# Rings of eight and sixteen, fills moved into the second attention, and softmax sums taken from the value product in the first attention

**Trace summary.** How to read it: one execution, slowest core, us unless ns; L and a number is a source line. 1 busy time by engine, 2 the same in 40 slices (tenths; PEclk the granted TensorE clock), 3 DMA queues, 4 the chain that set the end, 5 groups by cost and what they waited for, 6 DMA issues and landing times.

```text
span 2330.0 us, 92895 instructions
## 1 busy us (share of the span) xinstructions
PE 2108.4 (90%) x34792; PEld 1790.3 (77%) x34792; DVE 1737.7 (75%) x5975; ACT 1660.8 (71%) x3618; POOL 1552.6 (67%) x2524
## 2 busy tenths in 40 slices
PE   6999989994996999999999999999999999984665
PEld 4777767773995788888888888888888888873543
DVE  3878778774663688888888887888888888874568
ACT  3656656652773788988898888988898888873420
POOL 1555545553663568787888877887888878764566
PEclk9999999996997999999999999999999999997875
DMA  7243533211220002100000000000000000001257
GB/s 156 77 92 77 68 78 75 61 39 40 71 68 13 6 11 90 52 14 12 9 10 9 8 7 7 8 7 7 6 7 7 7 6 7 4 3 29 73 164 235
DMA packets 149993, 100.20 MB, mean 43 GB/s; under 512 B 48778, under 2 KB 131758, under 8 KB 149166
## 3 DMA queue, kind: packets, MB, share of 16 engines
q1 hardware_dynamic: 132910, 78.50, 13.6%
q0 software_dynamic: 16640, 15.76, 2.3%
HBM read 51.85 MB, written 56.80 MB: 47 GB/s over the span
## 4 chain that ended last, share of the span: by engine, by line
PE 78%; DVE 6%; DMA 5%; issue 4%; POOL 3%; ACT 1%; DVEq 1%; SPq 1%; POOLq 0%; ACTq 0%
PE pair L807 9%; PE core L854 6%; PE core L821 6%; PE pair L830 5%; PE bank L951 5%; PE bank L911 5%; PE bank L959 4%; PE pair L843 4%; PE core L654 4%; PE core L666 3%; PE pair L688 3%; PE pair L679 3%; PE bank L771 2%; PE pair L964 2%; PE core L785 2%
## 5 line engine op out<-in xcount | busy, mean ns | idle before, releaser
L1793 DVE TENSOR_REDUCE rdx<-core 128x16 f32<-128x1920 f32 (+1 forms) x128 | 284.7, 2224 | 97.1 <-PE core L821 97.1
L1333 POOL DMA_INDIRECT xs_d<-xpay,dest x256 | 278.4, 1087 | 85.3 <-issue 80.6
L1154 ACT ACTIVATE kbd<-core 128x1024 f32<-128x1024 f32 (+1 forms) x256 | 248.1, 1021 | 23.8 <-PE core L861 19.2
L1234 POOL TENSOR_SCALAR st_h<-st_h 128x1 f32<-128x1 f32 x192 | 44.8, 233 | 223.4 <-DVE st_h L1432 157.3
L821 PEld LDWEIGHTS core<-pTm,qT 32*128 32x128 f32 x4096 | 125.9, 186 | 56.9 <-issue 47.5
L1180 ACT ACT_TABLE_LOAD x128 | 164.2, 1283 | 2.2
L1134 ACT ACT_TABLE_LOAD x124 | 159.1, 1283 | 2.2
L1488 DVE TENSOR_REDUCE rdx<-core 128x8 f32<-128x960 f32 x128 | 142.3, 1153 | 24.1 <-PE core L654 23.2
L807 PE MATMUL pair<-zT,wq 128*128 128x128 f32 x1024 | 149.8, 290 | 1.8 <-ACT zT L1121 1.8
L821 PE MATMUL core<-pTm,qT 32*128 32x128 f32 (+1 forms) x4096 | 149.8, 283 | 0.4 <-ACT pTm L1159 0.4
L854 PE MATMUL core<-qT,pTm 32*128 32x128 f32 (+1 forms) x4096 | 149.1, 282 | 0.0
(11 more groups left out here) (267 smaller groups left out, 6809.4 us busy)
## 6 DMA issues: line engine op xcount, KB each, us to landing
c_d<-zeros SPq DMA_DIRECT2D x64, 256.0 KB
big<-c_d SPq DMA_DIRECT2D x64, 256.0 KB
big<-in_w SPq DMA_DIRECT2D x3, 2048.0 KB, 8.3
qT<-xs_d SPq DMA_DIRECT2D x72, 64.0 KB
vS<-xs_d SPq DMA_DIRECT2D x64, 65.0 KB, 1.8
xs_d<-zeros SPq DMA_DIRECT2D x8, 512.0 KB
yb<-y_d SPq DMA_DIRECT2D x64, 64.0 KB, 1.7
xs_d<-xpay,dest POOLq DMA_INDIRECT x256, 2.3
```

Source lines behind the costliest of these rows:

```text
L1154: af(pTb[0:u.T, 2 * k:2 * k + 2, :], core[0:u.T, 2 * k:2 * k + 2, :], ACT.Exp, scale=SCALE).then_inc(s_pexp, 1)
L1333: g_.indirect_dma_start(out=xs1_d, out_offset=bass.IndirectOffsetOnAxis(ap=dest[:, v.bs, k:k + 1], axis=0), in_=xpay[:, v.bs, k, :], in_of ...
L1793: v_.tensor_reduce(nm_part[0], core[:, :, 0:4 * T].rearrange("p g (c t) -> p g c t", c=4), AX.X, ALU.max, negate=True).then_inc(s_part, 1)
```

**Starting point.**

- time, median of 3 runs (lowest to highest): 2334.81 us (2334.54 to 2343.28)
- the profiled execution: its own time: 2331.75 us
- its span in the profile: 2330.0 us
- TensorE matmul busy: 2108.4 us, 90%
- VectorE busy: 1737.7 us, 75%
- ScalarE busy: 1660.8 us, 71%
- GpSimd busy: 1552.6 us, 67%

**Computes.**

```python
x = x + L0_xattn(layernorm(x), ctx)      # 64 batches, 128 tokens, 16 heads of 8; context 120 x 64
x = x + L0_ffn(layernorm(x))             # the best of 8 experts per token, 128 -> 512 -> 128
x = x + L1_xattn(layernorm(x), ctx)      # self attention, then cross attention, 16 heads of 32
x = x + L1_ffn(layernorm(x))             # 4 of 64 experts per token, 128 rows of room in each

def L0_xattn(x, z, Wq, Wkv, Wo):
    q, (k, v) = heads(x @ Wq.T), heads(z @ Wkv.T)
    attn = softmax(einsum('bqhd,bkhd->bhqk', q, k) * 8 ** -0.5)
    return einsum('bhqk,bkhd->bqhd', attn, v).reshape(B, xN, 128) @ Wo.T
```

**Modification.** First attention: the value buffer gets columns of ones beside each head's eight values, so that the value product yields the softmax sums too, in a result of 256 columns; the 16 matmuls for the sums go, the output projection becomes two matmuls that add up, and three operations of VectorE on this result are 256 columns wide. VectorE's drains become semaphore waits with other work in between, its order and those of TensorE, ScalarE and GpSimd change, and the ring of normalised rows grows from four to eight. The zero fills leave this stage: two go out in each second step of the first half of the second attention, and the last experts' weights are loaded after them in 16 pieces. The fill of the rows' memory is written in pieces of 2,080 bytes, pads with them, instead of 512 bytes with the pads apart. Second experts: sixteen buffers for loaded rows instead of eight, so a load waits for the scatter of the expert sixteen before; the ring of results stays at eight.

```diff
-        wqT0 = sb("wqT0", [P, P])
-        wkvT0 = sb("wkvT0", [LAT, 2 * P])
-        woT0 = sb("woT0", [P, P])
+        zeros4 = big[:, 0:512]
+        rows1_4 = big[:, 9760:9760 + 4 * (P + 2)]
+        rows1_i = rows1_4.bitcast(I32).rearrange("p (e c) -> p e c", c=P + 2)
+        wqT0 = big[:, 10368:10368 + P]
+        wkvT0 = big[0:LAT, 10496:10496 + 2 * P]
+        woT0 = big[:, 10752:10752 + 2 * P]
...
-        v_all = sb("vS", [P, 1024 + 32])
+        v_all = sb("vS", [P, VSLOT + 4 * VGROUP])
...
+        LOADS = 2 * RING
+        kbd_all = kbd[:, :, :].rearrange("p g w -> p (g w)")
+        xg1 = [(v_all if k < RING else kbd_all)[:, (P + 2) * (k % RING):(P + 2) * (k % RING + 1)]
+               for k in range(LOADS)]
...
             def start_rows1(k):
-                e = slice(8 * k, 8 * k + 8)
-                sp.dma_start(xs1_v[:, e, 0:P], zeros[:, :].unsqueeze(1).to_broadcast([P, 8, P]))\
+                sp.dma_start(xs1_4[:, 2 * k:2 * k + 2, :], rows1_4.unsqueeze(1).to_broadcast([P, 2, 4 * (P + 2)]))\
                     .then_inc(s_init1, 16)
-
-            def start_pads1():
-
-                sp.dma_start(xs1_v[:, :, P:P + 2],
-                             padlist1[:, :].bitcast(F32).rearrange("p (e c) -> p e c", c=2)).then_inc(s_init1, 16)
...
-                if u:
-                    sp.dma_start(c_rows[u.batch], zeros4).then_inc(s_c0, 16)
...
-                if t3 and t3.a and t3.batch in (4, 6):
-                    e = slice(0, E1 // 2) if t3.batch == 4 else slice(E1 // 2, E1)
+                if t3 and t3.a and t3.batch < n_c // 2:
+                    for k in range(2):
+                        sp.dma_start(c_rows[2 * t3.batch + k], zeros4).then_inc(s_c0, 16)
+                if t3 and t3.a and t3.batch == n_c // 2 + 2:
+                    sp.wait_ge(s_c0, 16 * n_c)
+                    sp.nop(nofuse=True)
+                if t3 and t3.a and n_c // 2 + 2 <= t3.batch < n_c // 2 + 10:
+                    k = t3.batch - n_c // 2 - 2
+                    e = slice(8 * k, 8 * k + 8)
                     sp.dma_start(w1_1[:, e, :], t["w1_1"][:, e, :]).then_inc(s_w1, 16)
-                if t3 and t3.a and t3.batch == 8:
-                    sp.dma_start(w2_1, t["w2_1"]).then_inc(s_w1, 16)
+                    e = slice(4 * k, 4 * k + 4)
+                    sp.dma_start(w2_1[:, e, :], t["w2_1"][:, e, :]).then_inc(s_w1, 16)
...
             def load_rows1(j):
-                if positive(n := j // RING):
-                    sp.wait_ge(s_ysc[j % RING], 16 * (TILES0 // RING + n))
+                if positive(n := j // RING - 1):
+                    sp.wait_ge(s_ysc[j % RING], SC + 16 * (TILES0 // RING + n))
                     sp.nop(nofuse=True)
-                sp.dma_start(xg1[:, j % RING, :], xs1_v[:, j, :]).then_inc(s_g[j % RING], 16)
-
-            for j in range(RING):
+                sp.dma_start(xg1[j % LOADS], xs1_v[:, j, :]).then_inc(s_rows[j % LOADS], 16)
+
+            for j in range(LOADS):
                 load_rows1(j)
             def store_last(i, k, more):
@@ -576,8 +584,8 @@
                 sp.nop(nofuse=True)
                 sp.dma_start(y127_d[bass.ds(i * RING + k, 1), :], ylast[127:128, k, :])\
                     .then_inc(s_yld[k], 16)
-                if i * RING + k + RING < E1:
-                    load_rows1(i * RING + k + RING)
+                if i * RING + k + LOADS < E1:
+                    load_rows1(i * RING + k + LOADS)
...
-            def denominators_a(t):
-
-                pe.wait_ge(s_aexp, t.n(2, 2))
-                for g in range(NG):
-                    for j in range(4):
-                        last = mm(dbank[32 * j:32 * j + 32, 0:P], dimcol[0:CTX, g, :],
-                                  weights_a(t, g)[:, j * P:(j + 1) * P], start=(g == 0), stop=(g == 3))
-                last.then_inc(s_aden, 1)
-
             def values_a(t):
                 pe.wait_ge(s_v, t.n(1, 1))
                 for g in range(NG):
                     for j in range(4):
-                        last = mm(obank[32 * j:32 * j + 32, 0:P],
-                                  vS[0:CTX, t.slot, (4 * g + j) * 32:(4 * g + j + 1) * 32],
-                                  weights_a(t, g)[:, j * P:(j + 1) * P], start=(g == 0), stop=(g == 3))
+                        at_v = VSLOT * t.slot + VGROUP * g - 16 * (g % 2) + 32 * j
+                        last = mm(obank[32 * j:32 * j + 32, g // 2 * P:g // 2 * P + P],
+                                  v_all[0:CTX, at_v:at_v + 32],
+                                  weights_a(t, g)[:, j * P:(j + 1) * P], start=(g % 2 == 0), stop=(g % 2 == 1))
                 last.then_inc(s_aval, 1)
             def half_a(at):
@@ -702,21 +702,22 @@
                     score_rows_a(u)
                 if h:
                     pe.wait_ge(s_zT, h.n(1, 1))
+                if t3:
+                    pe.wait_ge(s_xn, t3.n(1, 1))
+                    tr(m0[:, 256:384], xnR[:, t3.batch % 8, :], ident).then_inc(s_xnt, 1)
+                if h:
                     if u:
                         pe.wait_ge(s_v, u.n(1, 1))
                     mm(m1[:, 0:P], wqT0[:, :], zT[:, :], start=True, stop=True)
                     mm(m1[:, P:P + CTX], wkvT0[:, 0:P], cT[:, :], start=True, stop=True)
                     mm(m1[0:CTX, 256:384], cT[:, :], wkvT0[:, P:2 * P], start=True, stop=True)\
                         .then_inc(s_qps, 1)
-                if t3:
-                    pe.wait_ge(s_xn, t3.n(1, 1))
-                    tr(m0[:, 256:384], xnR[:, t3.batch % 4, :], ident).then_inc(s_xnt, 1)
                 if t4:
                     pe.wait_ge(s_lg, t4.n(1, 1))
                 if t5:
                     pe.wait_ge(s_cumr, t5.n(1, 1))
-                if t:
-                    denominators_a(t)
+                if t3:
+                    router_logits(t3, dbank, wrT0, E0)
                 if u:
                     pe.wait_ge(s_anm, u.n(1, 1))
                     if t2:
@@ -727,19 +728,15 @@
                     pe.wait_ge(s_oT, t2.n(1, 1))
                     if t3:
                         pe.wait_ge(s_xnT, t3.n(1, 1))
-                    mm(m0[:, 0:P], oT[:, t2.slot, 0:P], woT0[:, :], start=True, stop=True)\
+                    mm(m0[:, 0:P], oT[:, t2.slot, 0:P], woT0[:, 0:P], start=True, stop=False)
+                    mm(m0[:, 0:P], oT[:, t2.slot, P:2 * P], woT0[:, P:2 * P], start=False, stop=True)\
                         .then_inc(s_li1, 1)
+                if t4:
+                    router_counts(t4, dbank[:, P:2 * P], E0)
                 if u:
                     score_columns_a(u)
                 if t:
                     values_a(t)
-                if t and (t3 or t4):
-                    pe.wait_ge(s_adenT, t.n(1, 1))
-                if t3:
-                    pe.wait_ge(s_xnT, t3.n(1, 1))
-                    router_logits(t3, dbank, wrT0, E0)
-                if t4:
-                    router_counts(t4, dbank[:, P:2 * P], E0)
...
-                if t5:
-                    if t5.off == 0 and isinstance(t5.i, int):
-                        pool.wait_ge(s_init, 16 * NINIT)
-                    pool.wait_ge(s_dest, t5.n(1, 1))
-                    pool.nop(nofuse=True)
-                    g_.indirect_dma_start(out=list0_d, out_offset=bass.IndirectOffsetOnAxis(
-                        ap=dest[:, t5.bs, 0:1], axis=0), in_=tokid[:, t5.bs:t5.bs + 1],
-                        in_offset=None).then_inc(s_sc[t5.bs], 16)
-                    g_.indirect_dma_start(out=xs_d, out_offset=bass.IndirectOffsetOnAxis(
-                        ap=dest[:, t5.bs, 0:1], axis=0), in_=xnR[:, t5.batch % 4, :],
-                        in_offset=None).then_inc(s_sc[t5.bs], 16)
                 if t2:
                     pool.wait_ge(s_nvar, t2.n(1, 1))
                     pool.nop(nofuse=True)
                     rstd(st_n, s_nadd, t2.n(1, 1)).then_inc(s_nrstd, 1)
                     pool.wait_ge(s_nrstd, t2.n(1, 1))
                     pool.nop(nofuse=True)
-                    if positive(n := t2.pair(32) - 32):
-                        pool.wait_ge(s_sc[t2.bs], n)
+                    if positive(n := t2.batch // 8 * 32):
+                        pool.wait_ge(s_sc[t2.batch % 8], n)
                         pool.nop(nofuse=True)
                     if positive(n := t2.n(1, -1)):
                         pool.wait_ge(s_xnt, n)
                         pool.nop(nofuse=True)
-                    normalise(xnR[:, t2.batch % 4, :], xres[:, t2.batch, :], st_n).then_inc(s_xn, 1)
+                    normalise(xnR[:, t2.batch % 8, :], xres[:, t2.batch, :], st_n).then_inc(s_xn, 1)
+                if t5:
+                    if t5.off == 0 and isinstance(t5.i, int):
+                        pool.wait_ge(s_init, 16 * NINIT)
+                    pool.wait_ge(s_dest, t5.n(1, 1))
+                    pool.nop(nofuse=True)
+                    s = t5.batch % 8
+                    g_.indirect_dma_start(out=list0_d, out_offset=bass.IndirectOffsetOnAxis(
```

(172 more changed lines are left out.)

62 lines of the change are left out of this document (29 added, 33 removed).

**Effect.** Faster: a run takes 2.5% less time than it did.

The changed kernel takes 2278.20 us (median of 4 runs, 2273.15 to 2284.38), the kernel before 2334.68 us (4 runs). The ratio is 0.9754, with a 95% interval of 0.9726 to 0.9783: 2.5% faster, inside the forecast range. The profiled execution took 2273.15 us, its span is 2271.4 us.

The account below looks back on a forecast made before the run. TensorE was taken to bound the first attention, VectorE close behind, and GpSimd's scatters the last experts after the change. 2334.8 - 40 - 8 - 18 = 2269 us; predicted 2268 us, between 2238 and 2302 us.

Parts of the forecast that it names:

- the forecast step: First attention: 6.95 us per step, from TensorE's 7.60 us without the sums' 1.01 us, plus a second projection matmul.
- The 40 us: First attention: 0.65 us less per step over 62 steps, 40 us saved.
- The rival: First attention: VectorE's wider operations and value product close a loop, step 8.0 us; kernel 2352 us; slower at chance 0.03.
- the 6.4 us: First attention: VectorE's work per step, from 5.95 us, with at most 0.15 us more on each of three widened operations.
- The fills: Without zero fills, about 4 us less in the first 60 us and 4 us less waiting before the first experts.
- free in the second attention: Second attention: it has room for the moved fills, so no change in time was expected there.
- The last experts: Second experts: sixteen buffers end TensorE's row wait, GpSimd's scatters limit at about 1.3 us per expert, 18 us less over 64.

**Why the prediction was right, and where its terms were off.**

**The main cause.** The kernel is 2.5% faster (2334.7 to 2278.2 us), most of all because TensorE no longer does 16 matmuls for the softmax sums in each of 64 steps of the first attention. They had held TensorE for 1.01 us in a step of 7.58 us in which it was the limit. With these matmuls alone put back into the changed kernel it took 2332.3 us, 53 us more, the step was 7.70 us instead of 7.04 to 7.08, and TensorE was busy 187.86 of 200 us as before the change (187.84). The other large part is the ring of sixteen loaded rows in the last experts: with eight put back alone the kernel took 2301.6 us, 21 us more. (Such costs are differences of ratios to the kernel before as it was measured beside each run, 2334.7 to 2343.4 us, and uncertain by 8 to 9 us each.)

**The step of the first attention: the gain right, the new limit another, the size too large.** The prediction read the limit off TensorE's chain, 7.60 us, took off 1.01 us, added 0.26 us for the second projection matmul, which makes 6.85 us, and came with a little for VectorE to 6.95 us, 40 us over the stage. The step is 7.04 to 7.08 us, and the stage gained 28.3 us. That TensorE's time was the limit and that its matmuls for the sums were what to save is shown. That its list would go on setting the step is not what happened: in the changed kernel TensorE's matmuls wait for the maxima in 61 of 64 steps, 25.6 us in all, and 0.7 us before. That the new limit lies only 0.1 us above the forecast step is luck. The 40 us were too large for two reasons.

First, a loop closed. The sums now come out of the value product at the end of TensorE's list, so VectorE's work on them stands behind it, and the maxima of the next batch stand behind that. The loop is VectorE's add of the maxima, the score columns on TensorE, value product, 1.6 us of VectorE, 2.2 us of maxima there, two transposes on TensorE, the next add. One more VectorE operation of 0.45 us in this loop made the step 0.33 us longer and the kernel 28 us slower; the same operation just ahead of the wait for the value product left the step at 7.04 to 7.08 us and cost 4 us, which is within the uncertainty. The prediction named this loop as the way to a slower kernel, at 8.0 us per step; it is real, and 0.9 us shorter than feared. The rival gave no terms for its 8.0 us. What the trace shows is that the work that does not hang on the value product runs while TensorE multiplies, and that VectorE is busy for 5.94 us of a regular step of 7.04 (255.00 to 262.04 us), not the 6.4 us that the prediction took; before it was 6.10 us in one of 7.59 (from 211.06 us). The three wide operations do add 0.41 us, but others are shorter in the new order, the normalising of a later batch (zS) 343 instead of 424 ns and the search for the largest value 159 instead of 238 ns, for a reason that no run shows. And the short pauses at the drains are gone; no run put the drains or the old order back, so what these are worth is not known. The Trainium skill (VectorE: DVE Perf Modes, The DRAIN you can't avoid) says that a semaphore behind every VectorE operation costs nothing extra. The trace agrees as far as it goes: operations that had 0.08 us of idle time before them behind a drain have none where a wait with other work in between took its place, as in these two lines of 100 to 500 us, first the kernel before (line, operation, count, busy us, mean ns, idle us before it in all), then the kernel after:

```profile
L1432 DVE BATCH_NORM_AGGREGATE st_h<-st_h 128x2 f32<-128x6 f32 x50 | 9.1, 182 | 4.0 <-issue 0.4
```

```profile
L1559 DVE BATCH_NORM_AGGREGATE st_h<-st_h 128x2 f32<-128x6 f32 x52 | 9.1, 175 | 0.0
```

Second, the forecast multiplied one regular step by 62. The gain of a regular step, 0.50 to 0.54 us, is 32 to 34 us over 63 steps; 3 to 6 us were given back in long steps. In the changed kernel 14 steps are over 0.8 us longer than the regular one, 7 before. Part of that can be chance: with the ring of eight loaded rows put back, which leaves this stage as it is, there were 11, and the stage took 468.5 instead of 472.0 us. In nine of the 14 the granted clock is 0.80 to 0.86, so TensorE runs for a part of them at the lower of its two clocks, 1.2 instead of 2.4 GHz. For example, after a pause of 2.6 us in which TensorE did nothing (2.30 us of it are the second window), the next 10.7 us had a granted clock of 0.70, and then it was full again (windows of the changed kernel: start and end, length, busy us of TensorE, of its weight loads, VectorE, ScalarE and GpSimd; the clock is the third number from the end):

```profile
169.00:172.00 3.00, 2.66 (x35) 1.81 (x26) 0.00 (x0) 1.44 (x2) 2.44 (x3) 1.00 0.04 3
172.00:174.30 2.30, 0.00 (x1) 0.01 (x2) 0.65 (x3) 0.59 (x3) 0.96 (x1) 0.90 0.09 29
174.30:185.00 10.70, 10.05 (x105) 8.38 (x106) 8.22 (x30) 5.14 (x13) 4.34 (x7) 0.70 0.14 51
185.00:192.00 7.00, 6.69 (x101) 5.36 (x100) 5.91 (x24) 4.86 (x12) 3.80 (x7) 1.00 0.13 44
```

Over the stage the clock is 0.98 before and 0.97 after, 0.95 with the operation ahead of the wait (19 long steps) and 0.93 with it behind (23). Why the clock falls in steps without such a pause was not settled: in 354 to 364 us of the changed kernel it is 0.83, after 7 us in which TensorE was busy for 6.65 us.

**The fills: too small, and in the wrong place.** The prediction gave the fills 4 us at the start and 4 us at the wait for the last scatter. The start gained 0.6 us: the DMA share of the first 60 us fell only from 0.79 to 0.69, for the loads of x and the context fill it. The passage to the first experts gained 6.2 us, 48.3 to 42.1 us, but with the zero fills back it took 43.6 us, within the 41.9 to 44.4 us of four runs without them; so the gain there comes from something else, of which the new order and the ring of eight normalised rows are the nearest, and which was not tried apart. What the fills did cost is long steps throughout the first attention: with the 64 fills put back, in pieces of 512 bytes, the kernel took 2305.0 us, 19 us more, with 24 long steps instead of 14 and the regular step still at 7.03 to 7.08 us. That holds for the changed kernel only. The kernel before had the same fills and 7 long steps, so something else in the change has a share in them, and what moving the fills alone would have gained in the kernel before is not known. The old fill of the rows' memory, with its small pieces, adds another 10 us, not much above the uncertainty. That the fills are free in the second attention, as forecast, holds: with them its length is 1359.9 us, without them 1359.8 us before and 1364.0 us in the run with the fills put back.

The Trainium skill (DMA: Bandwidth & Descriptors, Specifications) puts the smallest transfer for full rate at 512 bytes. By that rule the old pieces of 512 bytes would have been as good as 2 KB. No run here shows it either way: the run with the old fill of the rows back was 10 us slower and had 134,782 packets in the queue of these transfers instead of 120,430, but 8,207 more packets than in the other run were under 512 bytes, the pads, and neither run measures the rate of a transfer.

**The last experts: right, somewhat small.** The forecast was that sixteen buffers end TensorE's wait for rows and that GpSimd's scatters then set the pace at about 1.3 us per expert. They do: from the second on every scatter starts 1.28 us after the one before, and the 63 distances are the 80.6 us of the stage. The 18 us forecast were 24.2 us in the traces and 21 us in the timed run with eight buffers, since the stage before had 1.66 us per expert (104.8 us over 63), not the 1.58 us that the prediction took from a window of 60 us.

**The sum.** The forecast of 40, 8 and 18 us, 66 in all, met 28.3, 6.8 and 24.2, 59 in all (56.5 us in the timed runs): two terms too large, one too small. That the sum came within 10 us is in part that 12 us too much in the first term met 6 us too little in the last.

**What stays open.** The parts put back one at a time cost 53, 21, 19 and 10 us, 103 us together, and the whole change gave 57. So the rest of the change costs something, or the parts are worth less together. One part is in sight: with the sums put back the first attention took 529.0 us, 28.7 us more than in the kernel before. 8 us of that are the 0.12 us by which its regular step was longer; 21 us lie in long steps, 18 of them instead of 7. So something in the change other than the missing matmuls, the new order for example, seems to make steps long, and no run took that apart.

**What to carry to other kernels.**

When work is folded into another product, look at what now hangs on that product: time leaves one engine's list and can close a loop between two engines, and from then on only work inside the loop costs anything. The same dummy operation put once inside and once outside a suspected loop tells a loop from a full engine at once, if the regular step is compared and not only the kernel's time. And multiply the saving of a regular step only after listing all steps: here 3 to 6 of 32 to 34 us went into steps that were not regular, and in the changed kernel transfers that no row showed as a wait made more of them.

**What the runs showed of the hardware that was not expected.**

- Background traffic that nothing waits for slowed the changed kernel's first attention without touching its regular step. With the DMA share at 0.35 instead of 0.20 the same 6177 matmul instructions took 502 instead of 472 us, and VectorE had 19.7 us of unexplained pauses ahead of the value product instead of 4.8. The kernel before, at a share of 0.35, had no such loss: 7 long steps.
- TensorE's granted clock over the first attention went with the number of long steps: 0.98 at 7 (before), 0.97 at 11 and 14 (the ring of eight loaded rows back, and the changed kernel), 0.96 at 18 (sums back), 0.95 at 19 (the operation ahead of the wait), 0.94 at 24 (fills back), 0.93 at 23 (the operation in the loop), 0.92 at 29 (fills and rows back). It did not simply go with TensorE's load: with the sums back TensorE was busy 502.4 of 529 us, 95%, and had 0.96, and in the changed kernel 435.7 of 472 us, 92%, and had 0.97. Which comes first, the long step or the lower clock, is shown only where a pause of 2.3 us without any matmul stands ahead of the stretch at 0.70.
- A VectorE transpose of 256 columns takes 0.45 us and one of 128 columns 0.31 us, so the second 128 columns cost 0.14 us.
